# TensorE's order of work in an attention step: transposes, value products with the logits, queries, scores

**Profile.** How to read it: one execution, slowest core, us unless ns; L and a number is a source line. 1 busy time by engine, 2 the same in 40 slices (tenths; PEclk the granted TensorE clock), 3 DMA queues, 4 the chain that set the end, 5 groups by cost and what they waited for, 6 DMA issues and landing times.

```text
span 476.6 us, 10524 instructions
## 1 busy us (share of the span) xinstructions
PE 386.5 (81%) x3536; PEld 347.3 (73%) x3536; DVE 286.5 (60%) x708; ACT 186.5 (39%) x341; POOL 176.2 (37%) x198
## 2 busy tenths in 40 slices
PE   0734889999788978840199999999999999999990
PEld 0524779999687978830189999989899998887770
DVE  1279796888999999868054445555554444643320
ACT  1354767666567746420033322223233233122210
POOL 6237224343377438558202222222233322231212
PEclk9955775555567557755589999999999999999997
DMA  6998940000011001215312322223222333232101
GB/s 180 331 374 297 373 150 22 12 13 11 12 59 59 11 12 69 81 59 177 98 50 53 57 47 46 46 47 48 46 47 48 56 48 45 36 48 33 23 14 22
DMA packets 31144, 38.86 MB, mean 82 GB/s; under 512 B 3435, under 2 KB 27960, under 8 KB 31096
## 3 DMA queue, kind: packets, MB, share of 16 engines
q1 hardware_dynamic: 22856, 28.38, 18.2%
q0 software_dynamic: 7248, 9.72, 12.3%
q10 hardware_dynamic: 992, 0.09, 0.1%
HBM read 25.28 MB, written 12.90 MB: 80 GB/s over the span
## 4 chain that ended last, share of the span: by engine, by line
PE 66%; DVE 17%; issue 5%; DMA 4%; POOL 4%; ACT 1%; SPq 1%; POOLq 0%; DVEq 0%; ACTq 0%
PE pS L880 23%; PE pP L899 21%; PE pO L741 7%; PE pP L732 4%; POOL token_rows L486 3%; PE pT L792 3%; DVE mx L1123 2%; DMA prob<-in_v_b 2%; DVE xn L1070 2%; DVE prob L1130 1%; PE pS L838 1%; DVE qT L1188 1%; PE pO L857 1%; PE pS L818 1%; DVE rt_c L991 1%
## 5 line engine op out<-in xcount | busy, mean ns | idle before, releaser
L549 POOL DMA_INDIRECT out<-xn,blk_tok x39 | 60.8, 1559 | 178.8 <-ACT xn L682 143.9
L880 PE MATMUL pS<-probT,W 128*128 128x256 f16 (+1 forms) x1104 | 115.9, 260 | 0.1
L899 PE MATMUL pP<-W,hidS 128*128 x936 | 105.9, 273 | 3.4 <-issue 2.9
L880 PEld LDWEIGHTS pS<-probT,W 128*128 x1104 | 98.0, 98 | 13.9 <-issue 0.6
L899 PEld LDWEIGHTS pP<-W,hidS 128*128 128x128 f16 x936 | 90.8, 98 | 15.0 <-issue 4.3
L1282 DVE CAST hidS<-prob 128x512 f16<-128x512 f32 x78 | 33.5, 429 | 104.8 <-PE pP L899 83.5
L673 ACT ACTIVATE prob<-pS 128x512 f32<-128x512 f32 x78 | 46.6, 598 | 96.6 <-PE pS L880 96.6
L510 POOL TENSOR_TENSOR W<-W 128x1024 f16<-128x1024 f32 x20 | 47.1, 2365 | 87.2 <-ACT W L648 87.1
L741 PEld LDWEIGHTS pO<-vbd,probT 128*128 128x128 f32 (+1 forms) x320 | 62.4, 293 | 1.5 <-issue 1.2
L741 PE MATMUL pO<-vbd,probT 128*128 128x51 f32 (+1 forms) x320 | 61.9, 366 | 0.6 <-ACT probT L586 0.3
L1284 DVE TENSOR_TENSOR hidS<-prob,hidS 128x512 f16<-128x512 f32 x78 | 54.0, 692 | 2.7
(11 more groups left out here) (176 smaller groups left out, 432.5 us busy)
## 6 DMA issues: line engine op xcount, KB each, us to landing
W<-in_w SPq DMA_DIRECT2D x16, 1024.0 KB, 5.9
rows<-token_rows SPq DMA_DIRECT2D x39, 132.5 KB, 2.7
X<-in_x SPq DMA_DIRECT2D x4, 512.0 KB, 10.2
out<-X SPq DMA_DIRECT2D x16, 128.0 KB, 1.7
token_rows<-W SPq DMA_DIRECT2D x8, 132.5 KB, 2.2
out<-xn,blk_tok POOLq DMA_INDIRECT x39, 4.0
token_rows<-rows,sloti POOLq DMA_INDIRECT x24, 2.8
prob<-in_wkT SPq DMA_DIRECT2D x1, 256.0 KB
```

The source lines that it names most:

```text
L549: pool.indirect_dma_start(out=out[:, :], out_offset=bass.IndirectOffsetOnAxis(ap=blk_tok[:, n:n + 1], axis=0), in_=yb[:, i % 2, h, :], in_ ...
L880: mm = pe.matmul(hbank[s % NS][:, m * w:(m + 1) * w], We[:, at(e), k, ws, f * P:(f + 1) * P].rearrange("p o n -> p (o n)"), xT[:, xp, k, : ...
L899: mm = pe.matmul(ybank[i % 2][:, h * D:(h + 1) * D], hidS[:, s % NS, hp, m * w + h * P:m * w + (h + 1) * P], We[:, at(e), 2 + f // (KF // ...
```

**Timings so far.**

- time, median of 3 runs: 474.98 us
- profiled execution, its own time: 478.32 us
- its span in the trace: 476.6 us
- mean granted TensorE clock: 0.801
- TensorE busy: 386.5 us (81%)
- VectorE busy: 286.5 us (60%)
- ScalarE busy: 186.5 us (39%)
- GpSimd busy: 176.2 us (37%)
- value products, L741, 320: 61.9 us busy
- transposes of probabilities, L732, 160: 36.3 us busy
- TensorE idle before the queries, L792, waiting for VectorE's xnT: 21.0 us

**Task.**

```python
def _L0_xattn_ref(hidden_states, context, attention_mask, q_w, q_b, k_w, k_b, v_w, v_b):
    q = _split_heads(hidden_states @ q_w.T + q_b)
    k = _split_heads(context @ k_w.T + k_b)
    v = _split_heads(context @ v_w.T + v_b)
    scores = jnp.einsum('bhqd,bhkd->bhqk', q, k) / jnp.sqrt(jnp.float32(HD))
    scores = jnp.where(mask, -jnp.inf, scores)
    probs = jax.nn.softmax(scores, axis=-1)
    ctx = jnp.einsum('bhqk,bhkd->bhqd', probs, v)
    ...
def _L0_ffn_ref(x, gate_w, w1, w2):
    gate_logits = jnp.einsum('bnd,de->bne', x, gate_w)
    gate_probs = jax.nn.softmax(gate_logits, axis=-1)
    top_k_probs, top_k_idx = jax.lax.top_k(gate_probs, TOP_K)
    top_k_weights = top_k_probs / jnp.sum(top_k_probs, axis=-1, keepdims=True)
    comb = jnp.sum(jax.nn.one_hot(top_k_idx, E, dtype=x.dtype) * top_k_weights[..., None], axis=2)
    h = jax.nn.gelu(jnp.einsum('bnd,edf->benf', x, w1))
    expert_out = jnp.einsum('benf,efd->bend', h, w2)
    return jnp.einsum('bne,bend->bnd', comb, expert_out)
x = x + jnp.tanh(g_xattn[0]) * _L0_xattn_ref(_layernorm(x, axis=-1), ctx_1024, ...)
x = x + jnp.tanh(g_ffn[0]) * _L0_ffn_ref(_layernorm(x, axis=-1), ...)
```

**Patch.** TensorE's program in a step was: transposes of chunks 0 and 1 of the probabilities, transpose of xn2, value products 0, transposes 2, transpose of xn, value products 1 and 2, queries, ranks, logits, scores. It becomes: all transposes, value products 0 and 1, logits, value products 2, queries, ranks, scores. The logits move from pS to free columns of pO (LO = 272), and VectorE copies them out after the statistics of the same step instead of at the start of the next.

```diff
--- before.py
+++ after.py
@@ -65,6 +65,7 @@
     POOL_LOW = (1,)
     WCH = 4 * E
     LG = SW
+    LO = H * VW
 
     xs = nc.dram_tensor("token_rows", [E * CAP, RW // 2], I32).ap()
 
@@ -761,10 +762,6 @@
                         mm = pe.transpose(pT[:, k * P:(k + 1) * P], xn2[:, r, k * P:(k + 1) * P], ident[:, :])
                     mm.then_inc(xn2T_ps, 1)
                 if live(tp):
-
-                    if some(tp):
-                        pe.wait_ge(att_done, tp)
-                    values(0)
                     probabilities(2)
                 t, a = s, u % 2
                 if live(t):
@@ -781,7 +778,26 @@
                         mm = pe.transpose(pT[:, k * P:(k + 1) * P], xn[:, a, k * P:(k + 1) * P], ident[:, :])
                     mm.then_inc(xnT_ps, 1)
                 if live(tp):
+
+                    if some(tp):
+                        pe.wait_ge(att_done, tp)
+                    if some(s - 5):
+                        pe.wait_ge(logit_sb, s - 5)
+                    values(0)
                     values(1)
+                t, a = s - 5, (u + 1) % 2
+                if live(t):
+                    pe.wait_ge(xn2T_sb, t + 1)
+                    if t == 0:
+                        pe.wait_ge(gate_in, 16)
+
+                    if some(t):
+                        pe.wait_ge(logit_sb, t)
+                    for k in range(KD):
+                        mm = pe.matmul(pO[:, LO:LO + E], xn2T[:, a, k * P:(k + 1) * P], gate[:, k, :],
+                                       start=(k == 0 and not live(tp)), stop=(k == KD - 1), skip_group_check=True)
+                    mm.then_inc(logit_ps, 1)
+                if live(tp):
                     values(2).then_inc(o_ps, 1)
                 t, a = s, u % 2
                 if live(t):
@@ -805,19 +821,6 @@
                             mm = pe.matmul(pR[:, k * E:(k + 1) * E], before[:, :], pick16[:, k, :],
                                            start=(k == 0), stop=True)
                     mm.then_inc(rank_ps, 1)
-                t, a = s - 5, (u + 1) % 2
-                if live(t):
-                    pe.wait_ge(xn2T_sb, t + 1)
-                    if isinstance(t, int) and t == 0:
-                        pe.wait_ge(gate_in, 16)
-
-                    pe.wait_ge(shift_done, 2 * min(s - 1, NT) if isinstance(s, int) else (s - 1) * 2)
-                    if some(t):
-                        pe.wait_ge(logit_sb, t)
-                    for k in range(KD):
-                        mm = pe.matmul(pS[:, 2, LG:LG + E], xn2T[:, a, k * P:(k + 1) * P], gate[:, k, :],
-                                       start=(k == 0), stop=(k == KD - 1))
-                    mm.then_inc(logit_ps, 1)
                 t, a = s - 1, (u + 1) % 2
                 if live(t):
                     b = batch_of(pe, t)
@@ -1039,6 +1042,7 @@
                     dve.wait_ge(route_done, base + n)
 
                 dve.wait_ge(rank_ps, g + 1)
+                dve.wait_ge(s_ps, min(t0 + 2 * UNROLL + 2, NT))
                 done(dve.tensor_tensor(R["rank"][:, :, :], pR[:, 0:GT * E].rearrange("p (t e) -> p t e", t=GT),
                                        count[:, :].rearrange("p (o e) -> p o e", o=1).broadcast_to([P, GT, E]), ALU.add))
                 after()
@@ -1102,14 +1106,6 @@
 
                     dve.wait_ge(rstd1_done, 1 if isinstance(s, int) and s < NT // 4 else 4)
                     normalise(s, u % 2)
-                t = s - 6
-                if live(t):
-
-                    dve.wait_ge(s_ps, min(s - 1, NT) if isinstance(s, int) else s - 1)
-                    n = dve.snap(t + 1)
-                    dve.wait_ge(const_made, CONSTS)
-                    dve.wait_ge(logit_ps, n)
-                    dve.tensor_copy(logit[:, at(t), :].rearrange("p o e -> p (o e)"), pS[:, 2, LG:LG + E]).then_inc(logit_sb, 1)
                 if grp is not None and u == 3:
                     give_slots(grp, s - (2 * UNROLL + 3))
                 if grp is not None and u == 1:
@@ -1172,6 +1168,10 @@
                     dve.bn_aggr(mv2[:, a, :], stat2[:, a, :]).then_inc(mv2_done, 1)
                     dve.wait_ge(mv2_done, t + 1)
                     dve.tensor_scalar(ve2[:, a, :], mv2[:, a, 1:2], EPS, None, ALU.add).then_inc(ve2_done, 1)
+                t = s - 5
+                if live(t):
+                    dve.wait_ge(logit_ps, t + 1)
+                    dve.tensor_copy(logit[:, t, :], pO[:, LO:LO + E]).then_inc(logit_sb, 1)
                 t = s
                 if live(t) and u not in POOL_LOW:
                     dve.wait_ge(w_hi, t * 2 + 2)
```

**Forecast.** TensorE was taken as the limit at clock 0.50 from 70 to 120 us, VectorE around each routing. Gaps of 2.3 us plus about 1.2 us of drain, less about 1 us, gave 2.5 us slower: 477.5 us, range 474.0 to 480.5.

**After the run.** Slower: a run takes 0.87% more time than it did.

| | before | after |
|---|---|---|
| median (range) | 475.03 us (474.62 to 475.37) | 478.60 us (477.83 to 479.42) |
| ratio to before, 95% interval | | 1.0087 (1.006 to 1.0113) |
| profiled execution, its own time | 478.32 us | 477.83 us |
| its span | 476.6 us | 476.1 us |
| mean granted TensorE clock | 0.801 | 0.828 |

The change made the kernel 0.9% slower, 3.6 us by the medians. Each ratio in this document compares only executions within 1.5% of their kernel's fastest, while medians and ranges are of all executions. The two profiled executions cannot show that by their lengths: that of before was 3.3 us above its own median.

The account below looks back on a forecast made before the run.

Parts of the forecast that it names:

- TensorE is the limit in about 6.5 steps: Attention steps, 70 to 120 us: TensorE without gaps at clock 0.50; about 6.5 steps times 0.35 us is 2.3 us slower.
- No switching cost to win back: TensorE's matmuls follow at about 0.2 us each beside transpose or product, so a run of transposes saves nothing.
- The second transpose waits for ScalarE's copy, 0.35 us a step: Both transposes write the same pT columns; with the first value products gone as cover, TensorE idles 0.35 us per step.
- VectorE already waits 0.56 us: VectorE's wait for the value products, which end later by 0.9 us of logits plus the gap; pT returns later.
- the drain costs 1.2 us: End of attention: logits stand before the last value products, 0.5 to 0.9 us in each of two steps, about 1.2 us.
- About 1 us comes back: VectorE gets the transposed xn earlier, which was to win back about 1 us.
- The rival, a higher clock in the gaps: Gaps raise TensorE's clock from 0.50 in some steps, or earlier inputs feed VectorE better: about 473.5 us; faster 0.20.

**Why the prediction was right, and which of its steps were not.**

**The outcome and its main cause.** The changed kernel took 478.60 us against 475.03, ratio 1.0087 (1.006 to 1.0113); in a second comparison 1.0134 (1.0071 to 1.0198). The main cause is a ring between two engines that work in their own fixed order: VectorE reads the finished values, adds, takes statistics, makes the low part of the weights and of the queries; only then may TensorE transpose through pT again, and in the changed order every value product stands behind those transposes. In a step of before VectorE's part took 3.89 us, TensorE came 0.95 us after it, and TensorE's part, from the transposes of xn2 to the finished values, took 5.56 us: 10.40 us, with TensorE busy throughout. In a step of the changed kernel these were 3.96, 0.15 and 6.87 us: 10.98 us. TensorE's part ran at clock 0.50 in both. TensorE came for pT within 0.15 us and VectorE then stood idle for the values in four steps of one profile of the changed kernel and in five of a second, and in no step of two profiles of before. Three of the five took 10.94, 11.35 and 11.51 us, against 9.74, 9.49 and 9.47 us for the same steps of before in an execution of 470.24 us: 5.1 us of the 8.4 us by which the attention steps of these two executions differ.

The experiment that bears this out leaves TensorE's new order alone and takes 1.2 us out of VectorE's part of the ring in three steps of four, by making the weights before the wait for the values. The ratio to before was 1.0034 (0.9998 to 1.007), in a comparison that did not hold the changed kernel itself, and in its profile the step with a TensorE part of 6.87 us took 9.84 us instead of 10.98, as VectorE's part was 2.82 us instead of 3.96. Two things keep this from being complete. VectorE's whole wait for the values was still 11.9 us in that profile, of the slowest of twelve executions. And the median clock of the twelve was 0.83, against 0.82 with the change alone, so that a part of the gain may be the clock's.

**VectorE's waits and the length.** From VectorE's first maximum to its last reading of the values it is 156.5 us (38.13 to 194.64) in the 470.24 us execution of before, and 164.9 us (38.64 to 203.55) in one of the changed kernel. VectorE's waits there for the values, the transposed xn and the statistics of xn2 are 1.0 + 3.4 + 1.1 = 5.5 us and 12.0 + 0.9 + 1.6 = 14.5 us. Without them 151.0 and 150.4 us are left. These are a short execution of before and a long one of the changed kernel. In the first two profiles, 478.32 and 477.83 us, the same stretch is 163.4 and 164.4 us, the waits are 4.4 + 6.3 = 10.7 us and 11.2 + 1.2 + 1.4 = 13.8 us, and 152.7 and 150.6 us are left. So the waits account for the difference within about 2 us, and not closer.

**Direction and size: right, the size in part by luck.** 477.5 us was forecast with 474.0 to 480.5; the rise was forecast as 2.5 us and measured as 3.6 us by the medians. The forecast put 2.3 us of it down to a gap of 0.35 us in each of 6.5 steps; the traces show it in a few steps of 0.6 to 2.0 us each.

**"TensorE is the limit in about 6.5 steps": so in one kind of execution.** That was read from one profile of 478.32 us, in which TensorE was busy 10.00 of 10 us from 70 to 120 us at clock 0.50. In a second profile of the same kernel, of 470.24 us, the stretches of 10 us from 70 had TensorE busy 6.76, 10.00, 7.86 and 9.46 us at clocks 0.84, 0.50, 0.98 and 0.53. Both kinds are common: 36 of 76 executions of before had a mean clock of at most 0.81, as the first profile's 0.801, and 22 had at least 0.825. The count of steps therefore holds for some executions only, and even there a lengthened ring, and not TensorE's work, set the step of the changed kernel that was read (10.98 us against 10.40).

**"No switching cost to win back": nothing speaks against it.** With the transposes in one run and the logits left in place the kernel was not faster: ratio 1.0047 (1.0003 to 1.009).

**"The second transpose waits for ScalarE's copy, 0.35 us a step": half right, and not the largest wait.** It is there: in the step of the changed kernel with these 6.87 us, ScalarE's copy ended at 82.63 us and the transposes of xn began at 82.73, after 0.50 us in which TensorE loaded no weights. But the wait that counts more was missed. The transposes of xn need VectorE's normalised xn, which in most steps is made just after the low part of the queries. The first value products used to cover that. The timeline of the changed kernel, 144.5 to 157 us:

```profile
144.87 3.04 POOL L511 TENSOR_TENSOR W<-W 128x1024 f16<-128x1024 f32 x1
...
146.35 1.70 DVE L1074 TENSOR_SCALAR xn<-X,mv,rstd 128x256 f32<-128x256 f32 x1
...
148.11 0.44 PE L778 MATMUL pT<-ident,xn 128*128 128x128 f32 x2 [0.90 <-DVE xn L1074]
```

The waits of TensorE for it in the changed kernel are 6.3 us in all. Still it is not the main loss: with the first value products moved back ahead of these transposes, the ratio to before was still 1.0132 (1.0048 to 1.0216).

**"VectorE already waits 0.56 us" and "the drain costs 1.2 us": this is the term that was too small.** The later values were counted in the drain alone, where the logits do hold them back by 0.84 us. In the steady steps the later values and the later hand-back of pT were named and given no price. The room for them was small: in the step of before VectorE handed pT back at 94.63 us and TensorE came for it at 95.58, 0.95 us later, and 0.15 us of such a distance stays even where TensorE waits. The change adds 0.84 us of logits and 0.5 to 0.9 us of gap ahead of the transposes of xn, more than this room. That its parts do not add up like constant costs agrees with this: the same number of passes, added to the kernel before ahead of the last value products, had a ratio of 1.0008 (0.9964 to 1.0051), though with five of twelve executions at 479.1 to 481.8 us, where before had none above 477.8.

**"About 1 us comes back": too small, counted as waits.** VectorE's wait for the transposed xn fell from 6.3 and 3.4 us to 1.2 and 0.9 us.

**The rival, a higher clock in the gaps: the clock rose, the time did not fall.** Over 35 to 205 us the granted clock was 0.60 and 0.67 in two executions of before and 0.68 and 0.67 in two of the changed kernel. The mean clock over the whole execution was 0.801 in the first profile of before and 0.822 to 0.828 in the four executions of the changed kernel. Executions of before with a mean clock of 0.825 or more took 471.3 us at most; the changed kernel at 0.828 took 477.2 and 477.8 us. At the same clock the change thus costs about 6 us or more (an estimate from these times), and the clock hides a part of it.

**A wait that the change added elsewhere.** VectorE's routing now also waits for a set of scores. The two steps that hold the routing took 14.8 us in both profiles of before and in both of the changed kernel, so this shows no cost.

**What stays open.** The second half of the change alone (the logits in pO ahead of the last value products) had the ratio 1.0124 (1.0082 to 1.0167), while the same number of passes added to the kernel before had 1.0008, and with the logits in pO but behind the queries the ratio was still 1.0097 (1.0053 to 1.0142), there with a new wait of TensorE of 7.8 us. So a part of its cost may lie in the place, with the shared bank's waits and the later copy, or in the scores coming sooner after the queries; or the two may be closer than their ratios, as the executions with the extra passes spread from 471.45 to 481.81 us. No run separates these.

The Trainium skill, page "Perfetto Trace Analysis", section Optimization Strategies, advises to "optimize those engines that are blocking the critical path" when TensorE waits. The runs here agree in this sense: with 1.2 us moved on VectorE the ratio to before was 1.0034, against 1.0087 and 1.0134 with the new order of TensorE alone.

**What to carry to other kernels.**

Before reordering one engine's step, write down the ring through the other engine: from the event that hands a buffer back to the event that the other engine waits for, and compare its length with the step. An operation that looks like free filler between two dependent ones may be the cover for a wait; taking it out can lengthen the ring even if no work is added. And take a second profile before counting the steps in which an engine is the limit, as one execution may show only one of several kinds.

**What the runs showed of the hardware.**

**A busy TensorE at the lower clock.** In the profile of before TensorE was busy 10.00 of 10 us in five stretches in a row, at granted clock 0.50 in all five, the 1.2 GHz level. The Trainium skill, page "TensorE: Matmul & The Clock Gate", section What's actually happening, says that "the default state is throttled, and activity releases the throttle"; read as "busy is enough", it would put these 50 us at 2.4 GHz. The measured clock was 0.50 throughout, and the measurement decides: a TensorE without gaps is not by itself at the higher level. The clock's changes fell at other places in the second profile, and executions of the unchanged kernel took from 467.78 to 477.79 us.

**VectorE's normalisation took 0.40 or 1.70 us for the same 128x256.** In the changed kernel it began at 146.35 us, while GpSimd worked on W from 144.87 to 147.91, and took 1.70 us, to 148.05. In the kernel before it began at 94.55 and took 1.70 us, to 96.25, with GpSimd's work from 93.73 to 96.10. At 81.33 in the changed kernel it began 0.09 us ahead of GpSimd's work and took 0.40 us:

```profile
81.33 0.40 DVE L1074 TENSOR_SCALAR xn<-X,mv,rstd 128x256 f32<-128x256 f32 x1
81.42 2.30 POOL L511 TENSOR_TENSOR W<-W 128x1024 f16<-128x1024 f32 x1 [4.33 <-ACT W L649]
```

The Trainium skill, page "Perfetto Trace Analysis", section Optimizing Scalar/DVE Operations, says "GPSIMD and DVE share an SBUF read port"; these rows agree with it, as the normalisation that began during GpSimd's work ended 0.14 to 0.15 us behind it. It is this operation and not VectorE as a whole: the low part of the queries, which reads pT in PSUM, took 0.60 us for two at 94.03, during GpSimd's work, and 0.60 us at 80.81, ahead of it. No run here took GpSimd's work away.
